# Attention's matrix order: four score units and two product steps in turn

## The chip, the cores and the metric

The kernel runs on one NeuronCore of a Trainium2 chip. The metric is the device time of one execution in microseconds. TensorE multiplies matrices, ScalarE (ACT) computes exponentials and copies, VectorE (DVE) adds, GpSimd (POOL) prepares indices, SyncE (SP) issues DMAs. The engines run side by side, each through its own list of instructions in order, and wait for each other on semaphores.

## The reference, cut to what matters

One transformer layer over 4096 tokens of 256 channels: a normalisation, attention with 8 heads of 32 channels, a projection, and a mixture of 8 experts of which each token uses two. The change concerns attention alone:

```python
q = _l2norm(q)
k = _l2norm(k)
attn = jnp.einsum('bhsd,bhtd->bhst', q, k) * temperature[None]
attn = jax.nn.softmax(attn, axis=-1)
out = jnp.einsum('bhst,bhtd->bhsd', attn, v)
```

For each head that is a matrix of 4096 x 4096 scores, its exponentials, their sums over the keys, and their product with the values.

## The kernel before, in words

The kernel has five stages one after the other: queries, keys and values (`qkv_phase`), attention (`attention_phase`), projection and gate, the choice of experts, the experts and the output. The change is in the list of TensorE within `attention_phase` (L582 to L668).

Attention is cut into NSB = 16 blocks, two for each head; a block is 2048 queries of one head. A block goes over its keys in KT = 32 steps of 128 keys. One step has two score units (L584, `scores`), each with 1024 queries: two matmuls of 128 keys by 512 queries, into one of NS = 3 score buffers `ps_s` in PSUM, taken in turn. A unit may only be computed when ScalarE has read the buffer's previous content, the unit three before it (L590, `exp_done`). ScalarE turns each unit into exponentials with one ACTIVATE (L688), into `probs`, which has NP = 6 buffers of one step each; a buffer is used again when both its product and its add are done (L685, L686).

From a step's exponentials two things are made. TensorE multiplies them with the values (L598, `products`): four products in four column strips of the array, each of which the trace shows as two matmuls, all accumulated in `ps_o` over the 32 steps of a block. VectorE adds them up (L728), step by step in groups of 11, 11 and 10 steps: the first step of a group has no add, so 32 steps have 29 adds. TensorE then sums each group over the keys (`denominators`, L620), a few steps after the group's end, from within `products` (L609 to L614).

At the end of a block ScalarE copies `ps_o` to `out_raw` (L676, `copy_output`), in its list behind the exponential of the third unit of the next block (L690), and the denominators (L680). TensorE turns both (L633, L640), and VectorE inverts and multiplies (L703, L709). The first product step of the next block waits for the copy, as it writes `ps_o` again (L601).

The order of TensorE's list is written out by hand, over all blocks and heads, and every engine has its own order. SyncE loads each head's rows one head ahead (L559 to L562). VectorE's and ScalarE's lists go by units and steps and don't depend on TensorE's order except through the semaphores. `DEN_AFTER`, `TURN_DEN_AFTER` and `TURN_AFTER` (L491 to L493) say behind which product step of a block the smaller pieces of work come.

Of the kernel before, what the change touches and what calls it, by code (L numbers as in the profile page):

```python
# [24 lines left out]
KT = HW // P  # L25
# [450 lines left out]
def attention_phase(nc, qk_dram, shift_dram, v_sb, k_rows, q_rows, attn_dram):  # L476
# [5 lines left out]
    UNITS = HALVES * KT  # L482
# [4 lines left out]
    NSB = HEADS * SB  # L487
# [21 lines left out]
    with ExitStack() as ctx:  # L509
# [35 lines left out]
        @block.sync  # L545
        def _(sp):
            def load(h):
                u = h % 2
                for rows, part in ((0, 0), (D, 0), (2 * D, 1)):
                    sp.dma_start(k_rows[rows:rows + D, u].bitcast(F32),  # L550
                                 qk_dram[1, part, h * D:(h + 1) * D, :].bitcast(F32)).then_inc(head_loaded[u], DMA)
                sp.dma_start(q_rows[0:2 * D, u].bitcast(F32),
                             qk_dram[0, :, h * D:(h + 1) * D, :].bitcast(F32)).then_inc(head_loaded[u], DMA)
                sp.dma_start(q_rows[2 * D:3 * D, u].bitcast(F32),
                             qk_dram[0, 0, h * D:(h + 1) * D, :].bitcast(F32)).then_inc(head_loaded[u], DMA)
                sp.dma_start(q_rows[3 * D:3 * D + 1, u].bitcast(F32),
                             shift_dram[h:h + 1, :].bitcast(F32)).then_inc(head_loaded[u], DMA)

            load(1)  # L559
            for h in range(2, HEADS):  # L560
                sp.wait_ge(s_ready, HALVES * STEPS * (h - 1))
                load(h)  # L562

            early = slice(0, (HEADS - 2) * D)
            late = slice((HEADS - 2) * D, C)
            sp.wait_ge(out_ready, NSB - 2 * SB)
            sp.dma_start(attn_tok[:, :, early], out_tok[:, :, early]).then_inc(out_stored, DMA)
            for s in range(SB):
                sp.wait_ge(out_ready, NSB - SB + s + 1)
                tiles = slice(s * KT // SB, (s + 1) * KT // SB)  # L570
                sp.dma_start(attn_tok[:, tiles, late], out_tok[:, tiles, late]).then_inc(out_stored, DMA)
            sp.wait_ge(out_stored, DMA * (1 + SB))
# [9 lines left out]
        @block.tensor  # L582
        def _(pe):
            def scores(unit):  # L584
                m, half = unit // HALVES, unit % HALVES
                h, s, kt = m // STEPS, m // KT % SB, m % KT
                if h > 0 and m % STEPS == 0 and half == 0:
                    pe.wait_ge(head_loaded[h % 2], LOADS * ((h + 1) // 2))
                if unit >= NS:
                    pe.wait_ge(exp_done, unit - NS + 1)  # L590
                for j in range(HQ // TB):
                    q0 = (s * QB + half * (HQ // TB) + j) * TB
                    mm = nc.tensor.matmul(ps_s[:, unit % NS, j * TB:(j + 1) * TB],  # L593
                                          k_rows[:, h % 2, kt * P:(kt + 1) * P], q_rows[:, h % 2, q0:q0 + TB],
                                          start=True, stop=True)
                mm.then_inc(s_ready, 1)

            def products(m):  # L598
                h, n, kt = m // STEPS, m // KT, m % KT
                if kt == 0 and n > 0:  # L600
                    pe.wait_ge(o_copied, n)  # L601
                for j in range(QB):
                    if j % (QB // HALVES) == 0:
                        pe.wait_ge(exp_done, HALVES * m + j // (QB // HALVES) + 1)
                    mm = nc.tensor.matmul(ps_o[j * D:(j + 1) * D, :], v_sb[:, kt, h * D:(h + 1) * D],  # L605
                                          probs[:, m % NP, j * TB:(j + 1) * TB],
                                          start=kt == 0, stop=kt == KT - 1, tile_position=(0, j * D))
                mm.then_inc(pv_done, 1)
                if kt == DEN_AFTER[0]:  # L609
                    denominators(n, 0)  # L610
                if kt == DEN_AFTER[1]:
                    denominators(n, 1)
                if kt == DEN_AFTER[2] and n > 0:
                    denominators(n - 1, 2)  # L614
                if kt == TURN_DEN_AFTER and n > 0:
                    turn_denominators(n - 1)
                if kt == TURN_AFTER and n > 0:
                    turn(n - 1)

            def denominators(n, g):  # L620
                pe.wait_ge(add_done, ADDS * n + sum(GROUPS[:g + 1]) - (g + 1))
                if g == 0 and n > 0:
                    pe.wait_ge(out_ready, n)
                for j in range(QB):
                    mm = nc.tensor.matmul(ps_den[j * D:(j + 1) * D, :], ones[:],
                                          group_sum[:, (NG * n + g) % 2, j * TB:(j + 1) * TB],
                                          start=g == 0, stop=g == NG - 1, tile_position=(0, j * D))
                mm.then_inc(den_done, 1)

            def turn_denominators(n):  # L630
                pe.wait_ge(den_copied, n + 1)
                for t in range(TS):
                    mm = nc.tensor.transpose(ps_den[:, t * P:(t + 1) * P], den_raw[:, t * P:(t + 1) * P], ident[:])  # L633
                mm.then_inc(den_turned, 1)

            def turn(n):
                pe.wait_ge(o_copied, n + 1)
                pe.wait_ge(rden_ready, n + 1)
                for t in range(TS):
                    mm = nc.tensor.transpose(ps_den[:, t * P:(t + 1) * P], out_raw[:, t * P:(t + 1) * P], ident[:])  # L640
                mm.then_inc(turned, 1)

            pe.wait_ge(consts_set, 1)
            pe.wait_ge(ident_set, 2)
            for n in range(NSB):
                unit, step = UNITS * n, KT * n
                for _ in range(KT // 3):
                    scores(unit)
                    scores(unit + 1)
                    scores(unit + 2)  # L650
                    if step > 0:
                        products(step - 1)
                    scores(unit + 3)
                    scores(unit + 4)
                    scores(unit + 5)
                    products(step)
                    products(step + 1)
                    unit, step = unit + 6, step + 3
                scores(unit)
                scores(unit + 1)  # L660
                products(step - 1)
                scores(unit + 2)
                scores(unit + 3)
                products(step)
            products(KT * NSB - 1)
            denominators(NSB - 1, 2)
            turn_denominators(NSB - 1)
            turn(NSB - 1)  # L668
# [924 lines left out]
```

## Time and profile before

| | us |
|---|---|
| median of 3 runs | 1898.41 (1896.38 to 1900.51) |
| profiled execution | 1894.95 |
| its span, first to last instruction | 1893.2 |
| PE busy in the span | 1770.4 (94%) |
| DVE busy | 1457.4 (77%) |
| ACT busy | 1354.0 (72%) |

The mean granted TensorE clock of the profiled execution is 0.966 of full speed. PE is TensorE's matmuls, PEld its weight loads, which overlap them. Matmuls are pipelined, so a matmul's busy time is longer than the distance between two; distances are read from the starts.

### The profile page before, as it was taken

The numbers are of one execution on the slowest core, as the hardware profiler recorded it, in microseconds if no ns is written. First come the engines' busy times: TensorE is split into PE (matmuls) and PEld (weight loads), VectorE is DVE, ScalarE is ACT, GpSimd is POOL, SyncE is SP. The second block draws the span as 40 slices with busy tenths as digits, with TensorE's granted clock in tenths as the row PEclk, the third lists the DMA queues.
The fourth block names the chain that finished last, engine by engine and source line by source line (L and its number), as shares of the span: only waits on it lengthen the run. The fifth ranks groups of instructions, "written<-read, shape, count | busy, mean of one in ns | idle before, by whom it ended". The sixth has DMA issues, their size and how long they took to land. (4 is left out here: it accounts for less than half of the span.)

```text
span 1893.2 us, 30908 instructions
## 1 busy us (share of the span) xinstructions
PE 1770.4 (94%) x11676; PEld 1098.6 (58%) x11677; DVE 1457.4 (77%) x1183; ACT 1354.0 (72%) x1784; POOL 261.9 (14%) x245
## 2 busy tenths in 40 slices
PE   8969999999999999999999999969479999999993
PEld 6764444444444444444444444428479999999993
DVE  6858999999999999999999999954554454444443
ACT  4548888888888888888888888832265565555551
POOL 3000000000000000000000000000015555555551
PEclk9989999999999999999999999979689999999997
DMA  3662011011020020020022000029113433332236
GB/s 117 205 219 58 1 27 42 1 38 30 1 47 22 1 48 20 1 51 18 1 53 82 1 1 1 12 70 316 60 62 84 89 83 89 86 86 45 45 50 195
DMA packets 70397, 116.22 MB, mean 61 GB/s; under 512 B 11477, under 2 KB 46037, under 8 KB 68821
## 3 DMA queue, kind: packets, MB, share of 16 engines
q1 hardware_dynamic: 55212, 94.68, 16.6%
q0 software_dynamic: 14400, 19.93, 6.3%
q8 instruction: 65, 1.06, 0.2%
q10 hardware_dynamic: 688, 0.27, 0.1%
q14 instruction: 32, 0.26, 0.0%
HBM read 68.06 MB, written 43.65 MB: 59 GB/s over the span
## 5 line engine op out<-in xcount | busy, mean ns | idle before, releaser
L688 ACT ACTIVATE probs<-ps_s 128x1024 f32<-128x1024 f32 x1024 | 967.8, 1036 | 130.7 <-PE ps_s L593 128.3
L728 DVE TENSOR_TENSOR group_sum<-group_sum,probs 128x2048 f32<-128x2048 f32 x416 | 953.4, 2292 | 41.3 <-ACT probs L688 1.1
L593 PE MATMUL ps_s<-q_rows,k_rows 128*128 128x512 f32 x2048 | 595.4, 418 | 10.9 <-POOL ident L578 10.9
L593 PEld LDWEIGHTS ps_s<-q_rows,k_rows 128*128 128x128 f32 x2048 | 351.1, 189 | 372.8 <-ACT probs L688 303.0
L605 PE MATMUL ps_o<-probs,v_tokens 128*32 128x512 f32 x4096 | 513.3, 601 | 0.0
L1398 ACT ACTIVATE h_raw<-ps_h,b_cur 128x256 f32<-128x256 f32 x296 | 122.3, 464 | 163.2 <-PE ps_h L1354 158.4
L605 PEld LDWEIGHTS ps_o<-probs,v_tokens 128*32 128x32 f32 x4096 | 98.7, 108 | 223.2 <-issue 168.6
L1437 DVE TENSOR_TENSOR h_parts<-h_raw,h_parts 128x512 fp32r<-128x512 f32 x148 | 102.1, 692 | 127.3 <-ACT h_parts L1403 127.3
L1538 POOL MEMSET ident<- 128x128 f32 x1 | 0.2, 209 | 1126.8 <-POOLq L509 1126.8
L1311 POOL DMA_INDIRECT acc<-y,s_cols x74 | 126.4, 1708 | 53.0 <-issue 28.4
L1366 PE MATMUL ps_y<-w_first,h_parts 128*128 128x256 f32 x960 | 118.3, 284 | 0.0
L1354 PE MATMUL ps_h<-xt_parts,w_first 128*128 128x256 f32 x960 | 116.3, 281 | 2.1 <-DVE xt_parts L1429 1.5
L1354 PEld LDWEIGHTS ps_h<-xt_parts,w_first 128*128 128x128 f32 x960 | 114.0, 191 | 3.0 <-issue 2.9
L1366 PEld LDWEIGHTS ps_y<-w_first,h_parts 128*128 128x128 f32 x960 | 114.8, 193 | 0.0
L728 DVE TENSOR_TENSOR group_sum<-probs 128x2048 f32<-128x2048 f32 x48 | 109.7, 2286 | 6.2 <-ACT probs L688 6.0
L1445 DVE TENSOR_TENSOR y_bias<-ps_y,b_all 128x512 f32<-128x512 f32 x37 | 25.6, 691 | 96.4 <-PE ps_y L1366 96.4
L1403 ACT ACTIVATE h_parts<-h_raw 128x512 fp32r<-128x512 f32 x148 | 93.6, 632 | 7.6
L1366 PE MATMUL ps_y<-w_parts,h_parts 128*128 128x256 f32 x816 | 98.9, 281 | 0.0
L1354 PE MATMUL ps_h<-xt_parts,w_parts 128*128 128x256 f32 x816 | 96.9, 278 | 0.0
L1301 POOL DMA_INDIRECT x_slots<-tok,g_cols x78 | 90.3, 1157 | 45.4 <-POOL g_cols L1297 32.9
L1366 PEld LDWEIGHTS ps_y<-w_parts,h_parts 128*128 128x128 f32 x816 | 95.9, 190 | 0.0
L1354 PEld LDWEIGHTS ps_h<-xt_parts,w_parts 128*128 128x128 f32 x816 | 95.2, 188 | 0.0
(171 smaller groups left out, 1111.7 us busy)
## 6 DMA issues: line engine op xcount, KB each, us to landing
qk_parts<-parts SPq DMA_DIRECT2D x32, 512.0 KB, 3.4
w_raw<-W SPq DMA_DIRECT2D x16, 1024.0 KB, 5.5
k_rows<-qk_parts SPq DMA_DIRECT2D x21, 512.0 KB
x_blk<-x SPq DMA_DIRECT2D x16, 512.0 KB, 5.2
q_rows<-qk_parts SPq DMA_DIRECT2D x7, 1024.0 KB
a_blk<-attn SPq DMA_DIRECT2D x8, 512.0 KB, 4.6
acc<-x_res SPq DMA_DIRECT2D x8, 512.0 KB, 6.1
tok<-x_tok SPq DMA_DIRECT2D x8, 512.0 KB, 3.6
```

The lines of the kernel that those rows point to most:

```text
L593: mm = nc.tensor.matmul(ps_s[:, unit % NS, j * TB:(j + 1) * TB], k_rows[:, h % 2, kt * P:(kt + 1) * P], q_rows[:, h % 2, q0:q0 + TB], star ...
L605: mm = nc.tensor.matmul(ps_o[j * D:(j + 1) * D, :], v_sb[:, kt, h * D:(h + 1) * D], probs[:, m % NP, j * TB:(j + 1) * TB], start=kt == 0, ...
L688: nc.scalar.activation(probs[:, m % NP, half * HQ:(half + 1) * HQ], ps_s[:, unit % NS], ACT.Exp).then_inc(exp_done, 1)
L728: nc.vector.tensor_tensor(group_sum[:, (NG * n + g) % 2], first, probs[:, m % NP], ALU.add).then_inc(add_done, 1)
L1301: nc.gpsimd.indirect_dma_start(out=x_slots[:, c], out_offset=None, in_=tok_dram[:, :], in_offset=bass.IndirectOffsetOnAxis(ap=g_cols[:, c: ...
L1311: nc.gpsimd.indirect_dma_start(out=acc_dram[:, :], out_offset=bass.IndirectOffsetOnAxis(ap=s_cols[:, c:c + 1], axis=0), in_=y[:, c], in_of ...
L1354: mm = nc.tensor.matmul(ps_h[:, jb, k], w1[u][:, a, c, j * P:(j + 1) * P], xt[:, b, c], start=n == 0, stop=n == CC * len(TERMS) - 1)
L1366: mm = nc.tensor.matmul(ps_y[:, s], h[:, a, j, s * P:(s + 1) * P], w2[u][:, b, j], start=j == 0 and n == 0 and s == 0, stop=j == HJ - 1 an ...
L1398: last = nc.scalar.activation(h_raw[:, jb % 2, k], ps_h[:, jb, k], ACT.Gelu, bias=b1_cur[:, u, j:j + 1])
L1403: nc.scalar.activation(h[:, HIGH, jb * PAIR:(jb + 1) * PAIR], h_raw[:, jb % 2], ACT.Copy).then_inc(h_high, 1)
L1437: nc.vector.tensor_tensor(h[:, LOW, jb * PAIR:(jb + 1) * PAIR], h_raw[:, jb % 2], h[:, HIGH, jb * PAIR:(jb + 1) * PAIR].bitcast(F32), ALU. ...
L1445: nc.vector.tensor_tensor(y_bias[:], ps_y[:], b2_all[:, bass.ds(e, 1)].to_broadcast([P, CH, C]), ALU.add).then_inc(bias_added, 1)
```

## The change

TensorE's list of scores and products is in batches of the same form over all blocks: four score units (two steps), then two product steps, each batch's products one step behind its scores. Before, a repeated pattern over three steps had three units, one product step, three units, two product steps, ten times in a block, and a shorter pattern for the block's last two steps. Each step's instructions, the other engines' lists, the buffers and the semaphores are the same.

```diff
-            for n in range(NSB):
-                unit, step = UNITS * n, KT * n
-                for _ in range(KT // 3):
+            for pair in range(KT * NSB // 2):
+                for unit in range(4 * pair, 4 * pair + 4):
                     scores(unit)
-                    scores(unit + 1)
-                    scores(unit + 2)
-                    if step > 0:
-                        products(step - 1)
-                    scores(unit + 3)
-                    scores(unit + 4)
-                    scores(unit + 5)
-                    products(step)
-                    products(step + 1)
-                    unit, step = unit + 6, step + 3
-                scores(unit)
-                scores(unit + 1)
-                products(step - 1)
-                scores(unit + 2)
-                scores(unit + 3)
-                products(step)
+                if pair > 0:
+                    products(2 * pair - 1)
+                products(2 * pair)
             products(KT * NSB - 1)
             denominators(NSB - 1, 2)
```

## Rows read from the trace of the kernel before

**Rows 1.** Busy time of each engine by stage (attention is the second line)
```profile
core 0: us, PE busy (x) PEld busy (x) DVE busy (x) ACT busy (x) POOL busy (x), PEclk, DMA share, GB/s
...
139.00:1256.00 1117.00, 1112.56 (x6640) 473.67 (x6640) 1069.52 (x495) 982.08 (x1056) 0.43 (x2) 1.00 0.10 24
...
```

**Rows 2.** Order of time, VectorE: first add, a block, last adds; start, us, instruction
```profile
144.75 2.29 DVE L728 TENSOR_TENSOR group_sum<-probs 128x2048 f32<-128x2048 f32 x1 [5.66 <-ACT probs L688]
...
561.62 2.29 DVE L728 TENSOR_TENSOR group_sum<-probs 128x2048 f32<-128x2048 f32 x1
564.01 11.88 DVE L728 TENSOR_TENSOR group_sum<-group_sum,probs 128x2048 f32<-128x2048 f32 x5
575.81 0.25 DVE L703 RECIPROCAL rden<-ps_den 128x16 f32<-128x16 f32 x1
576.00 7.09 DVE L728 TENSOR_TENSOR group_sum<-group_sum,probs 128x2048 f32<-128x2048 f32 x3
...
631.03 2.29 DVE L728 TENSOR_TENSOR group_sum<-probs 128x2048 f32<-128x2048 f32 x1
...
1248.92 7.08 DVE L728 TENSOR_TENSOR group_sum<-group_sum,probs 128x2048 f32<-128x2048 f32 x3
```

**Rows 3.** Order of time, early in attention: scores, exps and products
```profile
153.50 1.22 PEld L593 LDWEIGHTS ps_s<-q_rows,k_rows 128*128 128x128 f32 x6 [0.84 <-ACT probs L688]
...
154.35 5.61 ACT L688 ACTIVATE probs<-ps_s 128x1024 f32<-128x1024 f32 x6 [0.67 <-PE ps_s L593]
155.09 0.16 PEld L605 LDWEIGHTS ps_o<-probs,v_tokens 128*32 128x32 f32 x8 [0.37 <-issue]
...
156.09 0.77 PEld L593 LDWEIGHTS ps_s<-q_rows,k_rows 128*128 128x128 f32 x4 [0.84 <-ACT probs L688]
...
157.26 0.30 PEld L593 LDWEIGHTS ps_s<-q_rows,k_rows 128*128 128x128 f32 x2 [0.41 <-ACT probs L688]
157.93 0.16 PEld L605 LDWEIGHTS ps_o<-probs,v_tokens 128*32 128x32 f32 x8 [0.37 <-issue]
...
159.78 0.30 PEld L593 LDWEIGHTS ps_s<-q_rows,k_rows 128*128 128x128 f32 x2 [0.84 <-ACT probs L688]
```

**Rows 4.** Order of time, the same block as rows 2: denominators, turns, exps
```profile
564.34 0.16 PEld L605 LDWEIGHTS ps_o<-probs,v_tokens 128*32 128x32 f32 x8 [0.37 <-issue]
564.34 1.06 PE L605 MATMUL ps_o<-probs,v_tokens 128*32 128x512 f32 x8
564.80 0.13 PEld L625 LDWEIGHTS ps_den<-group_sum,ones 128*32 128x32 f32 x4 [0.30 <-issue]
...
566.20 1.23 PEld L593 LDWEIGHTS ps_s<-q_rows,k_rows 128*128 128x128 f32 x6 [0.84 <-ACT probs L688]
...
570.49 5.74 ACT L688 ACTIVATE probs<-ps_s 128x1024 f32<-128x1024 f32 x6 [0.18 <-PE ps_s L593]
...
572.21 0.42 PEld L633 LDWEIGHTS ps_den<-ident,den_raw 128*128 128x128 f32 x4 [0.84 <-issue]
...
572.60 1.23 PEld L593 LDWEIGHTS ps_s<-q_rows,k_rows 128*128 128x128 f32 x6
```

**Rows 5.** All exps (L688): count, shortest, median and longest in ns
```profile
L688 ACT ACTIVATE probs<-ps_s x1024: 1011/1031/1092, 140.9 to 1250.2; 128x1024 f32<-128x1024 f32 x171
```

**Rows 6.** Order of time, a block's start: the copy of ps_o and the products
```profile
560.05 0.62 ACT L676 ACTIVATE out_raw<-ps_o 128x512 f32<-128x512 f32 x1
...
560.90 0.16 PEld L605 LDWEIGHTS ps_o<-probs,v_tokens 128*32 128x32 f32 x8 [0.36 <-ACT out_raw L676]
560.90 1.92 PE L605 MATMUL ps_o<-probs,v_tokens 128*32 128x512 f32 x16
```

**Rows 7.** Order of time, shortly after attention's start: hand-over of a score and of an exp
```profile
147.31 1.23 PEld L593 LDWEIGHTS ps_s<-q_rows,k_rows 128*128 128x128 f32 x6 [0.84 <-ACT probs L688]
...
148.07 5.61 ACT L688 ACTIVATE probs<-ps_s 128x1024 f32<-128x1024 f32 x6 [1.52 <-PE ps_s L593]
...
150.99 0.30 PEld L593 LDWEIGHTS ps_s<-q_rows,k_rows 128*128 128x128 f32 x2 [0.34 <-ACT probs L688]
```

**Rows 8.** TensorE's first scores in order of time; then busy time and clock by stretch
```profile
139.72 5.46 PE L593 MATMUL ps_s<-q_rows,k_rows 128*128 128x512 f32 x12 [10.93 <-POOL ident L578]
...
139.60:142.20 2.60, 2.48 (x6) 2.00 (x7) 0.00 (x0) 1.87 (x3) 0.00 (x0) 0.50 0.88 214
142.20:145.00 2.80, 2.80 (x7) 1.67 (x6) 0.25 (x1) 2.80 (x4) 0.00 (x0) 0.50 1.07 222
...
153.50:159.80 6.30, 6.30 (x41) 2.61 (x37) 5.99 (x4) 5.63 (x7) 0.00 (x0) 1.00 0.12 26
```

## The prediction

> **What bounds the kernel now.** I read the stretches of the span first: attention, which alone is changed, runs from 139 to 1256 us, 59% of the 1893.2 us span. There TensorE is busy 1112.6 of 1117 us, VectorE 1069.5 and ScalarE 982.1, at granted clock 1.00 [rows 1]. A busy TensorE is not yet the bound, since its busy time includes matmuls that stand and wait; so I read VectorE in order of time next. One block of queries (32 key steps, 64 score units) begins with a first add of group 0 at 561.62 and the next at 631.03: a period of 69.41 us. Inside it the adds stand end to end: five start at 564.01 and take 11.88 us, so they start (11.88 - 2.29) / 4 = 2.40 us apart, and the reciprocal and the next add follow with no gap [rows 2]. Sixteen periods are 1110.6 us, against 1111.25 from the first add's start (144.75) to the last one's end (1248.92 + 7.08 = 1256.00). VectorE sets the pace: 29 adds for 32 steps, 2.17 us per step.
>
> TensorE, read in the same way where nothing but ScalarE holds it [rows 3], goes a little faster. Three units take 155.09 - 153.50 = 1.59 us, one product step 156.09 - 155.09 = 1.00, two steps 159.78 - 157.93 = 1.85. The present order, three, one, three, two, so costs 1.59 + 1.00 + 1.59 + 1.85 = 6.03 us in three steps, 64.3 us in 32. Three sets of denominators and two of turns come on top [rows 4]: a product step with denominators takes 566.20 - 564.34 = 1.86 where one alone takes 1.00, so 0.86 each; four turns take 572.60 - 572.21 = 0.39. Together 64.3 + 2.6 + 0.8 = 67.7 us. TensorE's slack against VectorE is only 1.7 us in a block. The order matters if it uses up more than that.
>
> **The change, part by part.** No instruction is added or removed: per block still 128 score matmuls and 256 product matmuls. SyncE's head loads wait on score counts and are issued a whole head, two blocks, ahead of use; GpSimd has nothing in this stage but two set-up instructions [rows 1]. Fewer switches between scores and products are a small gain: four units at 1.59 / 3 = 0.53 are 2.12, and with two steps 3.97 us per pair of steps, 63.5 in a block against 64.3.
>
> What costs is a wait. There are three score buffers. A fourth unit in a row writes the buffer of the first unit of the same batch, so it has to wait until that unit has been computed, taken by ScalarE and freed. Before, at most three stood in a row, and the buffers they needed had been filled in an earlier batch. Everything behind the fourth unit on TensorE's queue, the two product steps and the next batch, waits too. The chain of one batch, counted from the weight load of its first unit, by rows 3:
> - to the start of the first exp: 154.35 - 153.50 = 0.85 us. ScalarE is idle by then, since its previous four exps end earlier (below).
> - the exp itself: 1.03 us, the median [rows 5].
> - from its end to the weight load that waited: the third exp of that run starts 2 x (5.61 - 1.03) / 5 = 1.83 after 154.35 and ends at 157.21; the load waiting for that buffer starts at 157.26. So 0.05 us.
> - that unit's two matmuls, to the first product load: 157.93 - 157.26 = 0.67 us.
> - two product steps, to the next batch's first load: 1.85 us.
> Sum 0.85 + 1.03 + 0.05 + 0.67 + 1.85 = 4.45 us per pair, against 3.97 without the wait (0.34 us of standing, 0.14 of a slower restart) and against VectorE's 69.41 / 16 = 4.34 with all else included.
>
> ScalarE does not set the pace: its exps start (5.61 - 1.03) / 5 = 0.92 to (5.74 - 1.03) / 5 = 0.94 us apart [rows 3, 4], so the four of a batch end near 0.85 + 3 x 0.94 + 1.03 = 4.70 us, 0.25 into the next batch, before its first score arrives at 0.85. The products find their exps done: step 2p begins about 3.5 us into the batch, its second exp ends near 2.8. The six probability buffers are no limit either: they are held by a VectorE that now would wait for exps. Locally its 2.40 us is above 4.45 / 2 = 2.23 per step, so it falls behind by under 2 us in a group of adds, and the step without an add makes up for it.
>
> One more wait is moved. The last product step of a block and the first of the next now stand side by side, and between them ScalarE must copy ps_o. Before, three score units stood between them and hid most of this: 0.36 us was left [rows 6]. Now the copy can start when the first step's matmuls end, 1.06 us after its first load [rows 4], plus a signal of 0.05 as above; ScalarE comes free of the third exp at about that moment (0.85 + 3 x 0.94 = 3.67 us after the batch's start, against 2.60 + 1.06 + 0.05 = 3.71). The copy takes 0.62 and its signal 0.05, so the second step starts 1.06 + 0.05 + 0.62 + 0.05 = 1.78 after the first and takes 1.00: 2.78 in place of 1.85, 0.93 more. Bounds: 0 if the copy is hidden, 1.2 if about a third of an exp comes ahead of it.
>
> A block is then 16 x 4.45 + 3 x 0.86 + 2 x 0.39 + 0.93 = 71.20 + 2.58 + 0.78 + 0.93 = 75.5 us: 6.1 more than 69.4. Sixteen blocks cost 97.6 us; the first block has no denominators, turns or copy of a block before it, 0.86 + 0.78 + 0.93 = 2.6 less: **95 us more**. On the profiled execution (1894.95 us, of which 1.75 lie outside its span) this gives 1990; on the median of the runs, 1898.41, it gives 1993. I take 1992. All that follows attention starts 95 us later, unchanged.
>
> Bounds of the chain: below, an exp that starts 0.76 us after the load [rows 7] and lasts 1.01 [rows 5], and a restart at the plain 0.53: 0.76 + 1.01 + 0.05 + 0.53 + 1.85 = 4.20 per pair, a block of 70.6 without the copy's wait, 18 us more in all. Above, 0.85 + 1.09 [rows 5] + 0.06 (148.07 + 1.83 + 1.03 to the load at 150.99, [rows 7]) + 0.67 + 1.92 (how long 16 product matmuls are shown, [rows 6]) = 4.59, and 1.2 for the copy: a block of 78.0, 138 us more. The central value is nearer to the truth, because its terms are from one stretch in which a load already waits for an exp.
>
> **The rivals.**
> First, the wait disappears in slack and VectorE goes on setting the pace: about 1897 us, no change. For it speaks that VectorE stands end to end now and TensorE has 1.7 us to spare. It decides at 4.34 - 3.36 / 16 = 4.13 us per pair without the copy's wait, 4.07 with it: the fourth unit would have to cost under 0.16 us in all. Against it: a batch begins only when the products before it are issued, so the exp of its first unit cannot be earlier than its score, and even the low bound of the chain is 4.20. A gain is barely to be had, as 464 adds at these distances remain.
> Second, the wait is partly hidden, by a faster hand-over and a copy under other work: the low bound of 4.20, at most half the forecast's price, 1913 to 1945 us. For it speaks the one 0.76; against it the longer distance of 0.85 wherever ScalarE was idle for about as long as it would be here.
> Third, TensorE's clock falls. The opening stretch shows the lower of its two levels, 0.50 (1.2 GHz), after TensorE had idled 11 us; there 12 score matmuls took 5.46 us, two short waits among them, so they started about 5.46 / 12 = 0.45 us apart [rows 8], against 1.59 / 6 = 0.27. A pair at this level is 8 x 0.45 = 3.6 plus at most twice 1.85, about 7.3 us. A tenth of the 256 pairs there would add 26 x (7.3 - 4.45) = 74 us to the forecast: 2066. Against it: with TensorE waiting 0.41 us in a stretch of 6.3 us the granted clock is 1.00 [rows 3, 8], and about 0.34 in 4.45 is little more.
> The Trainium skill ("TensorE: Matmul & The Clock Gate", section "A second HAM failure mode: psum-queue depth-cycling") speaks for this third rival: a kernel cycling through PSUM banks idles briefly between groups of matmuls so often that the clock swings between its levels. By that rule the change would come out at 2066 or above; the granted clock of 1.00 over all of attention [rows 1] shows no such swing so far.
>
> **How the numbers follow.** The forecast, 1992, has 0.80; its own range is 1965 to 2020 (0.1 us per pair either way is 26 us). No change has 0.07, split 0.05 within 0.2% and 0.02 faster; the partly hidden wait 0.07; the clock 0.04; what I have not thought of, slower, 0.02. About 0.2% is what a measurement of this kernel can tell from no change. Faster 0.02, same 0.05, slower 0.93. The range reaches from the upper end of the partly hidden case to a copy and a chain at their upper side: 1943 to 2025.
>
> **What would show it.** In the trace after: the eight score loads of a batch in six and two, with about 0.34 us of idle before the two, released by ScalarE's exp; batches 4.45 us apart; ScalarE idle about 0.6 us before the first exp of each batch; VectorE with gaps between adds, waiting for exps; at a block's start one product load released by the copy of ps_o, about 0.9 us late; attention ending near 1351 us in place of 1256; granted clock 1.00 in it. If the adds still stand 2.40 us apart end to end over whole blocks, the first rival is right and I am wrong; if the two loads come with no idle before them, my reading of the three buffers is.

## The result, and the profile after

The changed kernel takes 1994.53 us (median; 1989.67 to 1996.77), the kernel before beside it on the same chip 1899.46: a ratio of 1.0495, 95% interval 1.0465 to 1.0525. It is slower by 95 us. Its profiled execution takes 1993.1 us, with a span of 1991.4.

Busy time by stage, as in [rows 1] (attention is the line from 139 to 1356):

```profile
139.00:1356.00 1217.00, 1132.42 (x6648) 474.07 (x6648) 1072.91 (x495) 984.38 (x1057) 0.50 (x2) 1.00 0.09 22
```

Attention is 98 us longer (its last denominators start at 1354.22 us in place of 1256.06; the stretch shown reaches 2 us further), and no engine has more to do: VectorE and ScalarE are busy within 4 us of what they were, and TensorE is shown busy 20 us longer for the same list of matmuls. The time is waiting. Who waits, in the same stretch (engine, line, who is waited for: us in all, times, longest; the exp is L674 here, the add L714, ScalarE's copy of ps_o L662):

```profile
engine line waited for: us in total, times, longest us
PEld ps_s L593 <- ACT probs L674: 375.2, 488, 1.0
ACT probs L674 <- PE ps_s L593: 226.4, 254, 1.5
...
DVE group_sum L714 <- ACT probs L674: 108.6, 127, 5.7
PE ps_s L593 <- ACT probs L674: 69.5, 255, 0.6
...
PEld ps_o L605 <- ACT out_raw L662: 24.4, 15, 1.6
```

Before, VectorE waited 7.1 us for exps in all; now 108.6. TensorE's matmuls themselves, not only their weight loads, stand 255 times for an exp, once in each of 255 of the 256 batches, and 15 times a product stands for the copy, once at the start of each block but the first.

Two batches of four units and two steps in order of time (start, us, instruction [idle before, what ended it]), answering to [rows 3]:

```profile
560.22 1.23 PEld L593 LDWEIGHTS ps_s<-q_rows,k_rows 128*128 128x128 f32 x6 [0.84 <-ACT probs L674]
...
561.07 3.77 ACT L674 ACTIVATE probs<-ps_s 128x1024 f32<-128x1024 f32 x4 [0.68 <-PE ps_s L593]
562.15 0.30 PEld L593 LDWEIGHTS ps_s<-q_rows,k_rows 128*128 128x128 f32 x2 [0.71 <-ACT probs L674]
562.15 0.73 PE L593 MATMUL ps_s<-q_rows,k_rows 128*128 128x512 f32 x2 [0.28 <-ACT probs L674]
562.82 0.16 PEld L605 LDWEIGHTS ps_o<-probs,v_tokens 128*32 128x32 f32 x8 [0.37 <-issue]
...
564.67 1.22 PEld L593 LDWEIGHTS ps_s<-q_rows,k_rows 128*128 128x128 f32 x6 [0.84 <-ACT probs L674]
...
569.12 1.24 PEld L593 LDWEIGHTS ps_s<-q_rows,k_rows 128*128 128x128 f32 x6 [0.84 <-ACT probs L674]
```

Six loads, then two that wait for the exp of the batch's first unit. They start 1.93 us into the batch, where three units alone take 1.59 [rows 3]: the 0.34 us of the forecast. The 0.84 us before the first score load of a batch is no such wait: it stands before score loads behind products whoever is named, "issue" too (592.24, below), while the last products go through. A batch is 564.67 - 560.22 = 4.45 us, and so is the next. ScalarE waits 0.68 us for the batch's first score.

VectorE in order of time, one block's adds to the next one's, answering to [rows 2]:

```profile
558.60 14.27 DVE L714 TENSOR_TENSOR group_sum<-group_sum,probs 128x2048 f32<-128x2048 f32 x6 [0.27 <-ACT probs L674]
573.79 2.29 DVE L714 TENSOR_TENSOR group_sum<-probs 128x2048 f32<-128x2048 f32 x1 [0.92 <-ACT probs L674]
...
634.40 14.28 DVE L714 TENSOR_TENSOR group_sum<-group_sum,probs 128x2048 f32<-128x2048 f32 x6 [0.27 <-ACT probs L674]
```

The adds that stood end to end now have gaps that end with an exp, and a block takes 634.40 - 558.60 = 75.80 us in place of 69.41.

A block's start, answering to [rows 6]:

```profile
592.24 1.23 PEld L593 LDWEIGHTS ps_s<-q_rows,k_rows 128*128 128x128 f32 x6 [0.84 <-issue]
...
594.84 0.16 PEld L605 LDWEIGHTS ps_o<-probs,v_tokens 128*32 128x32 f32 x8 [0.37 <-issue]
...
595.97 0.60 ACT L662 ACTIVATE out_raw<-ps_o 128x512 f32<-128x512 f32 x1
...
596.62 0.16 PEld L605 LDWEIGHTS ps_o<-probs,v_tokens 128*32 128x32 f32 x8 [1.62 <-ACT out_raw L662]
...
597.61 1.22 PEld L593 LDWEIGHTS ps_s<-q_rows,k_rows 128*128 128x128 f32 x6 [0.84 <-ACT probs L674]
```

This batch takes 597.61 - 592.24 = 5.37 us, 0.92 more than the others: its second product step starts 1.78 after the first, behind the copy.

### The profile page after: what moved, and what is told of

It reads as the page before. It is cut to its first block and busy times, and to the rows that moved or that the text cites. A ratio compares the mean times of both kernels' runs of the same rounds, so it can differ in the third digit from the quotient of the medians.

```text
span 1991.4 us, 30908 instructions
## 1 busy us (share of the span) xinstructions
PE 1786.1 (90%) x11676; PEld 1095.6 (55%) x11677; DVE 1460.3 (73%) x1183; ACT 1355.6 (68%) x1784; POOL 258.0 (13%) x245
## 5 line engine op out<-in xcount | busy, mean ns | idle before, releaser
L674 ACT ACTIVATE probs<-ps_s 128x1024 f32<-128x1024 f32 x1024 | 967.1, 1030 | 227.8 <-PE ps_s L593 226.4
L714 DVE TENSOR_TENSOR group_sum<-group_sum,probs 128x2048 f32<-128x2048 f32 x416 | 953.5, 2292 | 65.9 <-ACT probs L674 33.0
L593 PE MATMUL ps_s<-q_rows,k_rows 128*128 128x512 f32 x2048 | 613.8, 421 | 80.5 <-ACT probs L674 69.5
L593 PEld LDWEIGHTS ps_s<-q_rows,k_rows 128*128 128x128 f32 x2048 | 345.7, 188 | 438.4 <-ACT probs L674 375.2
L605 PE MATMUL ps_o<-probs,v_tokens 128*32 128x512 f32 x4096 | 502.0, 599 | 10.8 <-ACT out_raw L662 10.8
L605 PEld LDWEIGHTS ps_o<-probs,v_tokens 128*32 128x32 f32 x4096 | 103.9, 109 | 256.5 <-issue 163.6
L714 DVE TENSOR_TENSOR group_sum<-probs 128x2048 f32<-128x2048 f32 x48 | 110.0, 2292 | 75.6 <-ACT probs L674 75.6
```

Source lines behind the costliest of these rows:

```text
L674: nc.scalar.activation(probs[:, m % NP, half * HQ:(half + 1) * HQ], ps_s[:, unit % NS], ACT.Exp).then_inc(exp_done, 1)
L714: nc.vector.tensor_tensor(group_sum[:, (NG * n + g) % 2], first, probs[:, m % NP], ALU.add).then_inc(add_done, 1)
```

## The experiments

The theory: in a batch of four, the fourth unit waits for the exp of the first, and this chain through TensorE and ScalarE sets the pace. The rivals: that working in pairs of steps costs by itself; that the copy at a block's start is what costs; that VectorE's adds still hold part of the time. Times are medians, ratios to the kernel before on the same chip, with 95% intervals.

**e1: the fourth unit behind the first product step.**

```diff
-                for unit in range(4 * pair, 4 * pair + 4):
+                for unit in range(4 * pair, 4 * pair + 3):
                     scores(unit)
                 if pair > 0:
                     products(2 * pair - 1)
+                scores(4 * pair + 3)
                 products(2 * pair)
```

> The changed kernel with its fourth unit moved behind the first of the two product steps: three units, a step, one unit, a step. Theory (the fourth unit in a row waits for the exp of the first): the product step covers that wait, a pair takes 1.59 + 1.00 + 0.60 + 1.00 = 4.19 us in place of 4.45, and the copy of ps_o at a block's start costs a little more than now, about 1.1: a block of 16 x 4.19 + 2.6 + 0.8 + 1.1 = 71.5 us, about 1928 in all (1915 to 1940). Rival (the cost comes from working in pairs of steps, with the block's last and first product step in one pair): pairs are the same, so 1985 to 2000.

Measured: 1942.38 us, ratio 1.0226 (1.0202 to 1.0251). 52 of the 95 us go with the wait, and the pairs stay, so working in pairs is not the whole cost. What stays, 43 us, e1 doesn't split up further: its pairs have two runs of scores in place of one, and its blocks still have the copy. It is 14 us above the central value. A pair in its trace:

```profile
564.18 1.22 PEld L593 LDWEIGHTS ps_s<-q_rows,k_rows 128*128 128x128 f32 x6 [0.84 <-issue]
...
565.76 0.16 PEld L605 LDWEIGHTS ps_o<-probs,v_tokens 128*32 128x32 f32 x8 [0.36 <-issue]
...
566.76 0.30 PEld L593 LDWEIGHTS ps_s<-q_rows,k_rows 128*128 128x128 f32 x2 [0.84 <-ACT probs L675]
...
567.42 0.16 PEld L605 LDWEIGHTS ps_o<-probs,v_tokens 128*32 128x32 f32 x8 [0.36 <-issue]
...
568.42 1.23 PEld L593 LDWEIGHTS ps_s<-q_rows,k_rows 128*128 128x128 f32 x6 [0.84 <-ACT probs L675]
```

The single unit takes 0.66 us, not 0.60, with no more than the 0.84 us behind the products before it, and a pair 4.24.

**e4: the exp that is waited for made shorter.**

```diff
+                cols = HQ // 2 if unit % 4 == 0 and m >= NP else HQ
-                nc.scalar.activation(probs[:, m % NP, half * HQ:(half + 1) * HQ], ps_s[:, unit % NS],
+                nc.scalar.activation(probs[:, m % NP, half * HQ:half * HQ + cols], ps_s[:, unit % NS, 0:cols],
                                      ACT.Exp).then_inc(exp_done, 1)
```

> The changed kernel, in which the exp of the first unit of each batch does 512 of its 1024 columns; the other half is left out, and products and adds go over what stands in the buffer. All instructions stay, the order too; only the exp that the fourth unit waits for is shorter, about 0.60 in place of 1.03 us. Theory (the chain over that exp): a batch of 4.45 - 0.43 = 4.02 us, a block of 64.3 + 2.6 + 1.1 + 0.9 = 68.9 us, under VectorE's 69.4, so VectorE sets the pace again: about 1900 (1897 to 1912). Rival (the order costs by itself, not by that exp): 1980 to 1995.

Measured: 1896.29 us, ratio 0.9985 (0.9974 to 0.9996). With TensorE's order untouched, and one exp in four shorter, the whole loss is gone. A batch in its trace:

```profile
562.25 1.23 PEld L593 LDWEIGHTS ps_s<-q_rows,k_rows 128*128 128x128 f32 x6 [0.84 <-ACT probs L675]
...
563.10 3.35 ACT L675 ACTIVATE probs<-ps_s 128x512 f32<-128x512 f32 x4 [1.53 <-DVE group_sum L715]
...
563.75 0.30 PEld L593 LDWEIGHTS ps_s<-q_rows,k_rows 128*128 128x128 f32 x2 [0.27 <-ACT probs L675]
...
566.26 1.23 PEld L593 LDWEIGHTS ps_s<-q_rows,k_rows 128*128 128x128 f32 x6 [0.84 <-ACT probs L675]
```

The two loads come 1.50 us into the batch in place of 1.93, and the batch is 4.01 us. At its start ScalarE waits for VectorE, which itself waits for exps only three times in all of attention (6.4 us): its adds stand end to end and set the pace. First adds of a block stand at 560.74 and 630.04, so VectorE's own pace is 69.30 us a block.

**e3: eight units, four steps.**

```diff
-            for pair in range(KT * NSB // 2):
-                for unit in range(4 * pair, 4 * pair + 4):
+            for pair in range(KT * NSB // 4):
+                for unit in range(8 * pair, 8 * pair + 8):
                     scores(unit)
-                if pair > 0:
-                    products(2 * pair - 1)
-                products(2 * pair)
+                for step in range(max(4 * pair - 1, 0), 4 * pair + 3):
+                    products(step)
...
-    COPY_OUT_AFTER = 2
+    COPY_OUT_AFTER = 7
```

> Batches twice as long: eight units, then four product steps; ScalarE's copy of ps_o is moved behind the eighth unit. Theory (from the fourth unit on, each unit waits for the exp three before it): units four to eight follow ScalarE's 0.94 us, the eighth unit's load starts 1.93 + 4 x 0.94 = 5.69 us into the batch, products at 6.36, four steps take 1.85 + 2 x 0.86 = 3.57: 9.93 us for four steps, 79.4 a block, with denominators, turns and 1.7 for the copy about 85.2: some 150 us above the changed kernel, 2145 (2125 to 2165). Rival (the wait is paid once per batch, and fewer switches between scores and products are a gain): half as many waits, 1940 to 1975.

Measured: 2132.27 us, ratio 1.1237 (1.1208 to 1.1267). Each unit from the fourth on waits. Score loads of one batch:

```profile
570.20 1.24 PEld L593 LDWEIGHTS ps_s<-q_rows,k_rows 128*128 128x128 f32 x6 [0.84 <-issue]
...
572.14 0.30 PEld L593 LDWEIGHTS ps_s<-q_rows,k_rows 128*128 128x128 f32 x2 [0.70 <-ACT probs L673]
573.06 0.30 PEld L593 LDWEIGHTS ps_s<-q_rows,k_rows 128*128 128x128 f32 x2 [0.62 <-ACT probs L673]
573.98 0.30 PEld L593 LDWEIGHTS ps_s<-q_rows,k_rows 128*128 128x128 f32 x2 [0.62 <-ACT probs L673]
574.89 0.30 PEld L593 LDWEIGHTS ps_s<-q_rows,k_rows 128*128 128x128 f32 x2 [0.62 <-ACT probs L673]
576.30 0.30 PEld L593 LDWEIGHTS ps_s<-q_rows,k_rows 128*128 128x128 f32 x2 [1.11 <-ACT probs L673]
```

The first four of them come 0.92 us apart, at ScalarE's pace; the last is later, as ScalarE copies denominators in between (0.63 us at 574.70). TensorE waits for a buffer at each, and ScalarE in its turn stands idle before the next batch's first score (3.24 us at 603.34). The time lies in the range expected.

**e9: the changed kernel with VectorE's adds halved.**

```diff
+                cols = QB * TB if n == 0 else QB * TB // 2
...
-                    nc.vector.tensor_tensor(group_sum[:, (NG * n + g) % 2], first, probs[:, m % NP], ALU.add
+                    nc.vector.tensor_tensor(group_sum[:, (NG * n + g) % 2, 0:cols], first,
+                                            probs[:, m % NP, 0:cols], ALU.add
```

> The changed kernel with the same halved adds (the sums over half of the columns are left out from the second block on). Theory (the batch's chain through TensorE and ScalarE sets the pace, VectorE waits): no change, 1990 to 1997. Rival (VectorE's adds, of 2.40 us against 2.23 a step, still hold part of the 95 us, through probability buffers or denominators): 1960 to 1985.

Measured: 1993.02 us, ratio 1.051 (1.0484 to 1.0536). No change against 1994.53, and nothing of the rival's 1960 to 1985: VectorE is off the path.

**e2 and e5: the copy at a block's start.** In e2 each batch's products are one step later, so that a block's last step and the next block's first are in different batches:

```diff
                 if pair > 0:
+                    products(2 * pair - 2)
                     products(2 * pair - 1)
-                products(2 * pair)
+            products(KT * NSB - 2)
             products(KT * NSB - 1)
```

> The changed kernel with each batch's two product steps taken two steps behind its scores in place of one, so that a block's last product step and the next block's first are no longer side by side. Theory (the fourth unit's wait costs the most, the copy of ps_o 0.93 us in each of 15 blocks): the batch stays at 4.45 us, the copy is covered by the next batch's scores, 14 us less than the changed kernel: about 1980 (1975 to 1985). Rival (the copy is what costs most): most of the 95 us come back, 1900 to 1920.

Measured: 1990.94 us, ratio 1.0483 (1.0458 to 1.0507). The loss is not in the copy, but only 4 us came back, not 14. The trace shows where the rest went:

```profile
594.89 0.76 PEld L593 LDWEIGHTS ps_s<-q_rows,k_rows 128*128 128x128 f32 x4 [0.84 <-ACT probs L675]
...
595.03 0.60 ACT L663 ACTIVATE out_raw<-ps_o 128x512 f32<-128x512 f32 x1 [0.87 <-PE ps_o L605]
595.53 4.68 ACT L675 ACTIVATE probs<-ps_s 128x1024 f32<-128x1024 f32 x5
596.60 0.30 PEld L593 LDWEIGHTS ps_s<-q_rows,k_rows 128*128 128x128 f32 x2 [0.94 <-ACT probs L675]
597.51 0.30 PEld L593 LDWEIGHTS ps_s<-q_rows,k_rows 128*128 128x128 f32 x2 [0.62 <-ACT probs L675]
...
600.03 1.22 PEld L593 LDWEIGHTS ps_s<-q_rows,k_rows 128*128 128x128 f32 x6 [0.84 <-ACT probs L675]
```

The copy stands in ScalarE's list behind the third unit's exp, and now waits for products that TensorE does only after the fourth. The fourth unit's exp stands behind the copy and is late, and two units of the next batch wait for buffers: 600.03 - 594.89 = 5.14 us in place of 4.45. The wait had only changed its place. So in e5 the copy goes behind the fourth unit's exp:

```diff
-    COPY_OUT_AFTER = 2
+    COPY_OUT_AFTER = 3
```

> The order of e2_two_behind, with ScalarE's copy of ps_o moved from behind the third unit's exp of a block to behind the fourth's. In e2's trace the copy waits for the product step that comes after the fourth unit, and the fourth unit's exp stands behind the copy, so the next batch waited (5.14 us in place of 4.45). Theory (the copy costs the changed kernel 0.93 us a block, and in e2 0.69 of it came back as a late exp): with no exp of that batch behind the copy, every batch is 4.45 us plus denominators or turns, 15 x 0.93 = 14 us below the changed kernel: about 1980 (1976 to 1985). Rival (the block's start has another cost than the copy): 1988 to 1994, as e2.

Measured: 1981.67 us, ratio 1.044 (1.0417 to 1.0464): 13 us below the changed kernel. Most of its blocks take 74.84 us, where most of the changed kernel's take 75.77: the copy's 0.93 us a block is measured.

**e6: one add less, one set of denominators more, in the kernel before.**

```diff
-    GROUPS = [11, 11, 10]
+    GROUPS = [8, 8, 8, 8]
-    DEN_AFTER = [14, 25, 2]
+    DEN_AFTER = [11, 19, 27, 3]
...
```

> The kernel before, its order of scores and products unchanged, with VectorE's sums in four groups of 8 steps in place of 11, 11 and 10: one add less in a block (28 in place of 29, 2.40 us) and one set of denominators more on TensorE (0.86 us). Theory (VectorE sets the pace of the kernel before, TensorE has 1.7 us of slack in a block): VectorE needs 67.0 us a block, TensorE 67.7 + 0.86 = 68.6, which now binds: 0.8 us less in each of 16 blocks, 13 us: about 1886 (1880 to 1892). Rival (TensorE's list, busy over the whole stage, sets the pace before): 0.86 us more in each block, 14 us: about 1913.

Measured: 1914.68 us, ratio 1.0091 (1.0068 to 1.0114). My expectation fell, and the rival's number came. In its trace the old order runs without VectorE's hold (VectorE now waits for exps 66 times):

```profile
594.02 1.24 PEld L593 LDWEIGHTS ps_s<-q_rows,k_rows 128*128 128x128 f32 x6 [0.84 <-ACT probs L690]
...
597.79 0.30 PEld L593 LDWEIGHTS ps_s<-q_rows,k_rows 128*128 128x128 f32 x2 [0.41 <-ACT probs L690]
...
600.31 1.23 PEld L593 LDWEIGHTS ps_s<-q_rows,k_rows 128*128 128x128 f32 x6 [0.84 <-ACT probs L690]
```

Three steps take 6.29 us, not the 6.03 of the prediction: the third unit behind a single product step waits 0.41 us for the exp of the unit three before it. Most of its blocks take 70.5 us, 1.1 more than the 69.4 before; 0.86 of that is the set of denominators, the rest stays open. That raised the question that e8 answers.

**e8: the kernel before with VectorE's adds halved**, by the edit of e9.

> The kernel before with VectorE's adds over 1024 of the 2048 columns from the second block on; the sums over the other half are left out. Scores, exps and products are untouched. This takes VectorE off the path and shows what TensorE and ScalarE alone need for the old order. Theory 1 (the slack of 1.7 us in a block that the prediction gave TensorE): 67.7 us a block, 27 us less in all: about 1872 (1866 to 1878). Theory 2 (from e6's trace: left to itself the old order waits too, 0.41 us in three steps, 6.29 us in place of 6.03, and where a set of denominators stands in between the wait is smaller; so the old order was nearly as slow as VectorE): 69.0 to 69.4 us, 1892 to 1899.

Measured: 1894.29 us, ratio 0.9968 (0.9948 to 0.9987). First adds of two blocks:

```profile
561.75 1.23 DVE L729 TENSOR_TENSOR group_sum<-probs 128x1024 f32<-128x1024 f32 x1 [3.22 <-ACT probs L688]
...
631.16 1.23 DVE L729 TENSOR_TENSOR group_sum<-probs 128x1024 f32<-128x1024 f32 x1 [3.22 <-ACT probs L688]
```

The period is 69.41 us, the very one of [rows 2], with a VectorE that is busy 55% of the stage. The old order's own chain takes 69.41 us a block; VectorE alone, from e4, takes 69.30. In the kernel before the two lie 0.1 us apart, and the chain is the later one. Its own trace bears this out. From the second block to the eleventh the first adds of blocks stand 69.37 to 69.43 us apart. Then one add starts 0.46 us late (928.18), and while VectorE is behind, its blocks take only 69.31 and 69.32 us:

```profile
978.32 2.29 DVE L728 TENSOR_TENSOR group_sum<-probs 128x2048 f32<-128x2048 f32 x1
...
1047.63 2.29 DVE L728 TENSOR_TENSOR group_sum<-probs 128x2048 f32<-128x2048 f32 x1
```

The 5 us by which e8's median is lower are not in the block's period, and stay open; the runs of e8 spread over 15 us.

**e7: two units, one step.**

```diff
-            for pair in range(KT * NSB // 2):
-                for unit in range(4 * pair, 4 * pair + 4):
-                    scores(unit)
+            for pair in range(KT * NSB):
+                scores(2 * pair)
+                scores(2 * pair + 1)
                 if pair > 0:
-                    products(2 * pair - 1)
-                products(2 * pair)
+                    products(pair - 1)
```

> The changed kernel with two units and one product step in turn. Theory (no fourth unit in a row, so no wait for an exp of the same batch): 2 x 0.53 + 1.00 = 2.06 us a step, 65.9 a block, with denominators and turns 69.3; the copy of ps_o, behind the third unit's exp, delays the second product step of a block by about 1.4: 70.7 us a block, 20 above the kernel before: about 1918 (1905 to 1926). Rival (any strict alternation of whole steps costs, as it leaves TensorE no lead): 1960 to 1995.

Measured: 1944.08 us, ratio 1.0247 (1.0222 to 1.0272), 26 us above the expectation and below the rival's.

```profile
566.76 0.76 PEld L593 LDWEIGHTS ps_s<-q_rows,k_rows 128*128 128x128 f32 x4 [0.84 <-ACT probs L673]
...
567.88 0.16 PEld L605 LDWEIGHTS ps_o<-probs,v_tokens 128*32 128x32 f32 x8 [0.37 <-issue]
...
568.88 0.76 PEld L593 LDWEIGHTS ps_s<-q_rows,k_rows 128*128 128x128 f32 x4 [0.84 <-ACT probs L673]
```

No load waits within a batch. But two units take 1.12 us, where I had 2 x 0.53, and a step 2.12: 0.06 in each of 512 steps makes 31 us, enough for the whole miss. One unit takes 0.66 (e1), two 1.12, three 1.59 [rows 3]: these fit 0.20 us for each run of scores, which I take for the switch to products, and 0.465 for each unit.

**e10 and e11: three units, then the products of the three units before.** A product step is split into its two halves of queries, each issued with its unit; per block 20 batches of three and two of two. e11 has e6's four groups in addition.

```diff
...
+            unit, done = 0, 0
+            for size in ([3] * 20 + [2, 2]) * NSB:
+                for u in range(unit, unit + size):
+                    scores(u)
+                for u in range(done, unit):
+                    products(u)
+                unit, done = unit + size, unit
...
```

> A new order: three score units, then the products of the three units before them (a product step is taken in its two halves of two matmul pairs), 20 such batches and two of two units in a block. A batch is 1.59 + 1.42 = 3.01 us, in which three exps of 0.94 fit, and no unit waits for an exp of its own batch: 64.4 us a block, 67.8 with denominators and turns. Theory (VectorE's 69.4 us then bind): as the kernel before, 1895 to 1901. Rival (VectorE is not a bound by itself, only TensorE's and ScalarE's chain): 1870 to 1880.

> The order of e10 with VectorE's sums in four groups of 8: 28 adds a block (67.0 us on VectorE) and four sets of denominators (68.7 us on TensorE). Theory (the old order's own wait is what made e6 slow; without it the saved add counts): 68.7 us a block in place of 69.4, 11 us less than the kernel before: about 1887 (1882 to 1893). Rival (denominators cost more than the add that they save, whatever the order): 1908 to 1918, as e6.

Measured: e10 2006.11 us, ratio 1.0568 (1.0549 to 1.0588); e11 2020.33, ratio 1.0654 (1.0632 to 1.0676). Both theories and both rivals fell, as the batch itself was mis-sized. One batch of e10:

```profile
563.62 1.24 PEld L593 LDWEIGHTS ps_s<-q_rows,k_rows 128*128 128x128 f32 x6 [0.84 <-ACT probs L678]
...
565.22 0.16 PEld L605 LDWEIGHTS ps_o<-probs,v_tokens 128*32 128x32 f32 x8 [0.36 <-issue]
...
567.06 1.22 PEld L593 LDWEIGHTS ps_s<-q_rows,k_rows 128*128 128x128 f32 x6 [0.84 <-ACT probs L678]
```

Twelve product matmuls, three halves, hold TensorE from 565.22 to 567.06: 1.84 us, as much as the sixteen of two whole steps (1.85, [rows 3]). A batch is 3.44 us, not 3.01. e11 adds 14 us to e10, which is one more set of denominators in each of 16 blocks (0.86 each): here VectorE's saved add is worth nothing, as the blocks (76.4 us in e10, 77.3 in e11) are far longer than its adds need. Neither run says whether VectorE binds a better order.

## Why the prediction came out, and which step was wrong

**The chain of a batch: right, term by term.** 0.85 to the first exp (561.07 - 560.22), the waiting load at 1.93 (562.15), 0.67 to the products, 1.85 for the two steps; 4.45 in all. e1 takes the wait away by moving the unit, e4 by shortening the exp, e3 makes more of it: the time follows in all three. That the fourth unit waits for the first one's exp is shown, not only argued.

**The copy: right.** 0.93 forecast, 0.92 in the trace, 13 us in e5.

**The total: closer than its parts.** The medians differ by 95 us, the very sum of the forecast. That is in part luck: the profiled spans differ by 98, and this too is the sum of a term that was too small and one that was left out (next).

**The turns: mis-sized, by 0.34 us a block.** I took 0.39 for each of the two. The first set, behind step 5, falls between the two product steps of one batch:

```profile
609.97 0.16 PEld L605 LDWEIGHTS ps_o<-probs,v_tokens 128*32 128x32 f32 x8 [0.37 <-issue]
...
610.96 0.42 PEld L633 LDWEIGHTS ps_den<-ident,den_raw 128*128 128x128 f32 x4 [0.84 <-issue]
...
611.55 0.16 PEld L605 LDWEIGHTS ps_o<-probs,v_tokens 128*32 128x32 f32 x8 [0.17 <-issue]
...
612.55 1.23 PEld L593 LDWEIGHTS ps_s<-q_rows,k_rows 128*128 128x128 f32 x6 [0.84 <-ACT probs L674]
```

The two steps and the turns take 612.55 - 609.97 = 2.58 us in place of 1.85, 0.73 more: each step now costs what a single one does, 0.99 and 1.00, and the turns between them 0.59. The block is 71.20 + 2.58 + 0.73 + 0.39 + 0.92 = 75.8, as measured. Fifteen such sets make 5 us. The spans differ by only 3 more than forecast, as about 2 go the other way at attention's end, where the last denominators wait for VectorE's last adds: 4.69 us of idle before, 3.09 after. The forecast had no term for that.

**VectorE as the bound, and 1.7 us of slack on TensorE: wrong.** This was the first part of the prediction, whose 67.7 us a block for TensorE should have been 69.4. I read a row of adds without gaps as the pace, and summed TensorE's list without its wait: 6.03 us for three steps. The row that I took the hand-over from shows the wait, 0.41 us before the load at 157.26 [rows 3], and the same rows give 159.78 - 153.50 = 6.28 for the three steps. e6 and e8 show that the old order's own chain is 69.41 us a block, and VectorE, at 69.30 in e4, fits in just below it. The forecast survived, as it was counted from the measured 69.41 us and not from the 67.7, and as both engines come to the same 69.4 us to be beaten; that they lie so close was luck. But the point from which the first rival decides was misplaced: there was no slack for it to use, and any lengthening of the chain costs at least its whole length, as in e6.

**The unit's price without a wait: off.** 0.53 a unit was an average over three; it is 0.20 + 0.465 a unit. A batch of four without the wait would be 0.20 + 4 x 0.465 + 1.85 = 3.91, not 3.97. The wait therefore costs 0.54 us a batch. This changed nothing in the forecast, whose 4.45 doesn't contain it, but spoiled my expectations for e1 and e7.

**The other rivals.** The partly hidden wait didn't come: from its first load to the first exp a batch takes 0.77 us twice, early in the first block, and 0.84 or more in the other 254. The clock didn't fall: 1.00 over all of attention, with TensorE standing about 0.27 us in 255 batches. The Trainium skill's case of a clock that swings in a kernel that cycles through PSUM banks ("TensorE: Matmul & The Clock Gate", section "A second HAM failure mode: psum-queue depth-cycling") is not met here, and in e3, where each batch has five waits, the granted clock of attention is 1.00 too.

## What to carry to other kernels

Count the buffers between two engines against the longest run of writes in the order: a run longer than the number of buffers makes the producer wait for the consumer within the run, and everything behind it in its list waits along, so a longer run for fewer switches can cost more than it saves. A row of instructions without gaps on one engine doesn't prove that this engine alone is the bound: halve its work and see whether the period moves. When a wait is moved, look at what stands behind it on the other engine: in e2 the copy's wait only went from TensorE's list to ScalarE's.

## What I had not expected of the hardware

Products in column strips: three halves of a step, each filling two of the four strips, take 1.84 us, two whole steps 1.85 (e10). Here the odd half, with two strips empty, cost as much as a whole step. And by an estimate from the rows, a run of scores costs about 0.20 us of TensorE's time beside its units (0.66, 1.12, 1.59 us for one, two and three). This is one reason why the strict turn of two units and one step, with no wait for an exp in its batches, is still 45 us slower than the order before; the copy at a block's start is another.
